# Layer 0's edge attributes: loaded by a transposing DMA, in a stack padded from 96 to 128 columns, instead of turned by TensorE and copied by ScalarE

## What was changed

The stack gets 128 columns, the last 32 zero in the edges' rows and in the rows of `w_stack`. Each chunk's [128, 128] bf16 block is brought in by a DMA that transposes on its way, straight into the buffer that the matmul reads. TensorE's turn, ScalarE's copy, their PSUM bank and two semaphores go. TensorE's stages now lag 2, 1 and 0 pairs instead of 4, 3 and 2, and ScalarE's none. The stage that makes the stack fills the padding with two more memsets, and its stores and the buffer of attributes are a third wider.

```diff
@@ -44,7 +44,7 @@
 NPAD = TILES * P
 HEADS = 8
 PARTS = 6
-STACK = PARTS * DE
+STACK = P
 STACK_BLOCKS = 8
 TOTAL_PAIRS = STEPS // 2
 BLOCK_PAIRS = 8
@@ -932,21 +932,19 @@
         hot = st.sb("hot", [P, PAIRS, 2 * P], BF16)
         index = st.sb("index", [P, PAIRS // 2, 4], I32)
         prod = st.sb("prod", [P, 2, 2, D])
-        attr = st.sb("attr", [P, PAIRS, 2, STACK], BF16)
         attr_t = st.sb("attr_t", [STACK, PAIRS, 2 * P], BF16)
         hid_t = st.sb("hid_t", [P, 2, 2, 2 * P])
         gated = st.sb("gated", [P, 2, 2, D])
         p_dst = [st.ps(f"dst{i}", [P, 2 * HM]) for i in range(2)]
         p_hid = [st.ps(f"hid{i}", [P, 4 * P]) for i in range(2)]
         p_gate = [st.ps(f"gate{i}", [P, 4 * P]) for i in range(2)]
-        p_attr = st.ps("attr_ps", [STACK, 4 * P], BF16)
         s_got = [st.sem(f"got{k}") for k in range(PAIRS)]
         s_local = [st.sem(f"local{k}") for k in range(PAIRS // 2)]
         s_attr = [st.sem(f"attr{k}") for k in range(PAIRS)]
         s_stored = [st.sem(f"stored{k}") for k in range(PAIRS)]
         s_hot_out = [st.sem(f"hot_out{k}") for k in range(PAIRS // 2)]
         s_index, s_hot, s_dst, s_sum, s_clear = (st.sem(n) for n in ("index", "hot", "dst", "sum", "clear"))
-        s_aturn, s_attr_t, s_hturn, s_hid_t = (st.sem(n) for n in ("aturn", "attr_t", "hturn", "hid_t"))
+        s_hturn, s_hid_t = st.sem("hturn"), st.sem("hid_t")
         s_gmm, s_score = st.sem("gmm"), st.sem("score")
         block = st.block()
         payload = c.payload_dram[0:STEPS * P * F].rearrange("(q p f) -> q p f", p=P, f=2 * F)
@@ -974,15 +972,15 @@
                     sp_chunk[:] = load_four(nc, SP, c.chunk_at, 2 * q, CHUNKS * P * STACK)
                 if k % 2 == 0:
                     need(sp, s_hot, q - PAIRS + 2)
-                    if messages:
-                        need(sp, s_aturn, q - PAIRS + 2)
+                    need(sp, s_dst, q - PAIRS + 2)
                     half = it * (PAIRS // 2) + k // 2
                     sp.dma_start(local[:, k // 2, :], local_rows[bass.ds(half, 1), :].to_broadcast([P, 4 * P])
                                  ).then_inc(s_local[k // 2], 16)
                 if messages:
                     for j in range(2):
                         of = c.attr_dram[bass.ds(sp_chunk[k % 2 * 2 + j], P * STACK)]
-                        sp.dma_start(attr[:, k, j, :], of.rearrange("(p d) -> p d", p=P)).then_inc(s_attr[k], 16)
+                        sp.dma_start_transpose(attr_t[:, k, j * P:(j + 1) * P], of.rearrange("(p d) -> p d", p=P)
+                                               ).then_inc(s_attr[k], 16)
 
             def store_hot(it, k):
                 if k % 2 == 1:
@@ -1023,14 +1021,6 @@
         def _(pe):
             pe_tile = []
 
-            def turn_attr(it, k):
-                q = it * PAIRS + k
-                pe.wait_ge(s_attr[k], 32 * it + 32)
-                need(pe, s_attr_t, q)
-                for j in range(2):
-                    last = nc.tensor.transpose(p_attr[:, j * P:(j + 1) * P], attr[:, k, j, :], c.ident_bf[:])
-                last.then_inc(s_aturn, 1)
-
             def pick(it, k):
                 q, s = it * PAIRS + k, k % 2
                 if k % 2 == 0:
@@ -1038,7 +1028,7 @@
                 pe.wait_ge(s_hot, q + 1)
                 need(pe, s_sum, q - 1)
                 if messages:
-                    pe.wait_ge(s_attr_t, q + 1)
+                    pe.wait_ge(s_attr[k], 32 * it + 32)
                 for j in range(2):
                     to = p_dst[s][:, j * Q:(j + 1) * Q]
                     parts = table_flat[:, bass.ds(pe_tile[k % 2 * 2 + j], 3 * Q)]
@@ -1073,19 +1063,13 @@
                 last.then_inc(s_gmm, 1)
 
             if messages:
-                skewed(pe, [(4, gate_hidden), (3, turn_hidden), (2, pick), (0, turn_attr)], 4)
+                skewed(pe, [(2, gate_hidden), (1, turn_hidden), (0, pick)], 2)
             else:
                 skewed(pe, [(0, pick)], 0)
 
         if messages:
             @block.scalar
             def _(act):
-                def keep_attr(it, k):
-                    q = it * PAIRS + k
-                    act.wait_ge(s_aturn, q + 1)
-                    need(act, s_dst, q - PAIRS + 1)
-                    nc.scalar.copy(attr_t[:, k, :], p_attr[:, 0:2 * P]).then_inc(s_attr_t, 1)
-
                 def relu_hidden(it, k):
                     q, s = it * PAIRS + k, k % 2
                     act.wait_ge(s_hturn, q + 1)
@@ -1093,7 +1077,7 @@
                     nc.scalar.activation(hid_t[:, s, :, :].rearrange("p f e -> p (f e)"), p_hid[s][:],
                                          ACT.Relu).then_inc(s_hid_t, 1)
 
-                skewed(act, [(3, relu_hidden), (3, lambda it, k: store(act, it, k)), (0, keep_attr)], 3)
+                skewed(act, [(0, relu_hidden), (0, lambda it, k: store(act, it, k))], 0)
 
         @block.vector
         def _(dve):
@@ -1845,6 +1829,10 @@
         link = linker(pool, s_w)
         v = nc.gpsimd
         v.memset(zeros[:], 0.0).then_inc(s_zero, 1)
+        v.memset(parts[:, :, :, PARTS * DE:STACK], 0.0).then_inc(s_zero, 1)
+        pool.wait_ge(s_zero, 2)
+        v.memset(c.w_stack[PARTS * DE:STACK, :], 0.0).then_inc(s_zero, 1)
+        pool.wait_ge(s_zero, 3)
         link(v.tensor_copy(w_part[:, 0, :], c.w_edge[:]))
         link(v.tensor_tensor(w_rest[:], c.w_edge[:], w_part[:, 0, :], ALU.subtract))
         link(v.tensor_copy(w_part[:, 1, :], w_rest[:]))
@@ -1857,7 +1845,7 @@
             v.tensor_tensor(part(i, 5), rest[:, i], part(i, 3), ALU.subtract).then_inc(s_low, 1)
 
     def act(act):
-        act.wait_ge(s_zero, 1)
+        act.wait_ge(s_zero, 3)
         half = behind * STACK // (2 * STACK)
         act.dma_start(c.attr_dram[E * STACK:(E + behind) * STACK].rearrange("(p d) -> p d", d=2 * STACK),
                       zeros[0:half, :]).then_inc(s_tail, 16)
```

## The program it belongs to

```python
feats = jnp.concatenate([edges, nodes[senders], nodes[receivers]], axis=-1)   # edges: [50000, 16]
h = jax.nn.relu(feats @ msg_w1 + msg_b1)                                      # [50000, 256]
h = h @ msg_w2 + msg_b2
msgs = h @ msg_w3 + msg_b3
g = jax.nn.relu(msgs @ ag_w1 + ag_b1)
g = g @ ag_w2 + ag_b2
gate = (g @ ag_w3 + ag_b3)[:, 0]
attn = segment_softmax(gate, receivers)
aggr = segment_sum(attn[:, None] * msgs, receivers)
```

## Where the time went without the edit

| what | value |
|---|---|
| time, median of 3 runs (lowest to highest) | 2485.72 us (2483.47 to 2488.36) |
| the profiled execution's own time | 2481.05 us |
| its span | 2479.1 us |
| mean granted TensorE clock | 0.766 |
| busy over the span: PE, DVE, ACT, POOL | 74%, 61%, 38%, 52% |
| the loop `edge_scores` of layer 0 | about 240 to 871 us |
| DMA queue 1 (issued by SyncE) | 179,903 packets, 146.56 MB, their time 21.4% of 16 engines' span |
| loads of attributes in the loop | 416, 24.0 KB each |
| stores of the stack (`attr_dram<-stack_parts`) | 8, 1171.9 KB each, issued by ScalarE |

### Profiler output for the unedited kernel

How to read it: one execution, slowest core, us unless ns; L and a number is a source line. 1 busy time by engine, 2 the same in 40 slices (tenths; PEclk the granted TensorE clock), 3 DMA queues, 4 the chain that set the end, 5 groups by cost and what they waited for, 6 DMA issues and landing times. The chain is left out here.

```text
span 2479.1 us, 56422 instructions
## 1 busy us (share of the span) xinstructions
PE 1840.6 (74%) x11434; PEld 1468.9 (59%) x11435; DVE 1518.5 (61%) x4702; ACT 952.7 (38%) x2663; POOL 1279.9 (52%) x1385
## 2 busy tenths in 40 slices
PE   1208999999999959998666777766657677776773
PEld 1103888888888837777525666655542565665663
DVE  3715444444444469992356777777765667777775
ACT  0223333333333338882234444444423443444442
POOL 1322666656666500002037777777723777777771
PEclk9557999999999979999787655666758555556555
DMA  2233988889888838880045555555413444444441
GB/s 65 115 126 92 241 232 230 233 233 237 230 234 235 218 120 264 264 248 1 1 126 146 146 144 144 144 142 142 135 30 107 131 132 132 132 134 133 133 125 45
DMA packets 271845, 379.50 MB, mean 153 GB/s; under 512 B 101524, under 2 KB 171624, under 8 KB 270632
## 3 DMA queue, kind: packets, MB, share of 16 engines
q0 software_dynamic: 59904, 165.79, 26.2%
q1 hardware_dynamic: 179903, 146.56, 21.4%
q10 hardware_dynamic: 31929, 65.99, 7.1%
HBM read 287.34 MB, written 90.74 MB: 153 GB/s over the span
## 5 line engine op out<-in xcount | busy, mean ns | idle before, releaser
L1245 POOL DMA_INDIRECT edge_got<-gather_dram,edge_index x832 | 805.5, 968 | 290.7 <-issue 227.0
L1308 PE MATMUL edge_sum<-edge_got,edge_sum_hot 128*128 128x136 f32 (+1 forms) x1664 | 449.5, 419 | 241.5 <-DVE edge_got L1427 186.7
L1308 PEld LDWEIGHTS edge_sum<-edge_got,edge_sum_hot 128*128 128x128 f32 x1664 | 358.5, 297 | 285.9 <-issue 271.5
L1015 POOL DMA_INDIRECT score_got<-gather_dram,score_index x416 | 393.4, 946 | 249.6 <-issue 102.3
L1266 PE MATMUL edge_dst<-sums_table,edge_pick_hot 128*128 x2496 | 337.3, 291 | 76.2 <-DVE edge_prod L1369 55.2
L1120 DVE TENSOR_TENSOR score_got<-score_dst,score_got 128x512 f32<-128x512 f32 x208 | 143.9, 692 | 345.1 <-PE score_dst L1048 335.0
L1266 PEld LDWEIGHTS edge_dst<-sums_table,edge_pick_hot 128*128 128x128 bf16 x2496 | 274.6, 132 | 127.2 <-issue 95.1
L1071 PE MATMUL score_gate<-first_wg,score_hid_t 128*128 128x128 f32 x1664 | 297.1, 301 | 0.0
L1369 DVE TENSOR_TENSOR edge_prod<-edge_dst,edge_got 128x512 f32<-128x512 f32 x208 | 143.6, 690 | 241.9 <-DMA edge_got<-gather_dram,edge_index 208.8
L1339 ACT ACTIVATE edge_away<-keep_node_row,keep_neg_local 128x128 f32<-128x128 f32 x832 | 265.1, 390 | 0.0
L1093 ACT ACTIVATE score_hid_t<-score_hid 128x512 f32<-128x512 f32 x208 | 124.2, 597 | 341.6 <-PE score_hid L1059 333.5
(11 more groups left out here) (339 smaller groups left out, 2806.6 us busy)
## 6 DMA issues: line engine op xcount, KB each, us to landing
payload_dram<-score_got ACTq DMA_DIRECT2D x208, 257.0 KB
agg_pay<-payload_dram SPq DMA_DIRECT2D x208, 257.0 KB
edge_pick_hot<-hot_dram SPq DMA_DIRECT2D x208, 128.0 KB
score_local<-local_dram SPq DMA_DIRECT2D x104, 128.0 KB
hot_dram<-score_hot SPq DMA_DIRECT2D x104, 128.0 KB
edge_got<-gather_dram,edge_index POOLq DMA_INDIRECT x832
score_attr<-attr_dram SPq DMA_DIRECT2D x416, 24.0 KB
attr_dram<-stack_parts ACTq DMA_DIRECT2D x8, 1171.9 KB
```

The costliest lines, as they stand in the source:

```text
L1015: nc.gpsimd.indirect_dma_start(got[:, k, j, :], None, c.gather_dram[layer][:, :], bass.IndirectOffsetOnAxis(ap=index[:, k // 2, k % 2 * 2 ...
L1245: nc.gpsimd.indirect_dma_start(got[:, k, j, :], None, c.gather_dram[layer][:, :], bass.IndirectOffsetOnAxis(ap=index[:, k // 2 % 6, at:at ...
L1308: last = nc.tensor.matmul(p_sum[k % 4][:, j * F:(j + 1) * F], sum_hot[:, k // 2 % 4, at * P:(at + 1) * P], got[:, k, j, D:W], start=True, ...
```

## A guess before measuring

The prediction took the DMA engines to bound layer 0's loop once loads transpose: 2485.7 us before, plus 94 us in the loop and 25 us at the stack, gives 2605 us, range 2445 to 2900.

## Measured

The kernel now needs 4.7% more time.

The changed kernel takes 2597.35 us (median of 4 runs, 2595.54 to 2611.51) against 2485.95 us before: the ratio is 1.0473, with a 95% interval of 1.0448 to 1.0498. Its profiled span is 2596.3 us, 117.2 us more than before. The experiments' ratios further down are to 21 runs of the kernel before with a median of 2488.41 us. Only the kernel with a single transposing DMA for a pair had slow runs, two of its ten, which its ratio leaves out and its median counts.

What follows compares the result with a forecast made beforehand.

Steps and rivals of the forecast that it cites:

- Slower by about 119 us, to 2605 us: Whole kernel: 94 us more in layer 0's loop and 25 us more where the stack is made; chance of slower 0.69.
- the stack's stage: Making the stack: eight stores a third wider, up to 3.7 us more each, counted as 25 us with memsets.
- The loop turns DMA bound: Layer 0's loop: transposing costs at least another 0.75 us a pair, giving 3.5 us a pair and about 94 us more.
- 48 to 57 us come back from TensorE: Layer 0's loop: two turns fewer save 0.23 to 0.28 us a pair over 208 pairs, if nothing else took over.
- The strongest way to the other side: Transposing packets cost about what plain ones do; TensorE stays the limit, loop 50 us less, stack 25 us more: 2460 us.

## Looking back

### Why the number was right and the limit was not

The main cause: SyncE needs 1.17 us for each transposing DMA that it issues, for 128 and for 256 rows alike, against 0.33 us for the plain load in its place, and 416 of them in a loop of 208 pairs turned the issuing queue into what sets the pace. With plain loads of the same blocks and all else of the change kept, the loop took 608.8 us and the kernel 2481.5 us; with the transposing ones 727.6 us and 2597.4 us. With half as many transposing DMAs, each for twice the rows, the loop took 612.9 us and the kernel 2497.6 us. The kernel before has a loop of 632.8 us.

**Slower by about 119 us, to 2605 us: the total was right.** It measured 2597 us. The loop was put at 94 us more and measured 94.8 us; the stack's stage at 25 us and measured 22.7 us. The agreement on the loop is luck, as the next two points show: another limit than the one that was priced happened to cost the same.

**"The loop turns DMA bound": wrong, and this is the step that failed.** The prediction took a transposed packet to cost a DMA engine at least twice a plain one's time, 0.75 us more a pair, and to fill the engines. Both of its factors were too high. It took 47 ns for a packet, the mean of the whole queue, where the attributes' packets of the kernel before have a mean of 17.6 ns. And with one transposing DMA for a pair a transposed packet took 24.3 ns where a plain one of the same size took 19.9 ns, which is 0.07 us more a pair. With the packets of other transfers, which got longer, it is about 0.3 us a pair, and that had nearly no effect: the same bytes transposed by half the instructions lost 4.1 us of loop against plain loads. In the changed kernel the DMA share fell from 0.88 to 0.86.

The costs of a DMA are two, what the 16 engines need to move it and what its issuer needs to start it. The prediction priced only the first. SyncE's row was never in the sum, since the page doesn't count issuing as busy. In the trace before, SyncE issued a plain load every 0.46 us and stood 200.8 us of 560 us waiting for the one-hots. That is 2.2 us of slack for each round of two pairs (92 rounds of 6.08 us), and four transposing DMAs take 4.99 us of a round where four plain ones took 1.83 us, 3.16 us more. The excess of about 1.0 us over 104 rounds is 100 us: this sum, from the trace before and the price of transposing issues, would have given the loop's 94.8 us for the right reason.

The Trainium skill, page Advanced Engine Details and Errata, section X-Bar Transpose (TRN2), says that on trn2 transposing DMAs are as fast as regular ones. For the moving of the bytes these runs come near it, with 24.3 ns against 19.9 ns in the mean of a packet, the same median of 18 ns, and 4.1 us of a loop of 612.9 us; for the issue they don't, 1.17 us against 0.33 us, and here the issue decided.

**"48 to 57 us come back from TensorE": too much by half.** The prediction took the busy time of TensorE's turns as the time that a pair gets back. With plain loads in place of the transposing ones 24.0 us of the loop came back. The turn did take TensorE's time, but it stood between the pick and the gate, where the gate has to wait for ScalarE's relu anyway. The busy times also overstate the turn: it moves the gate's start by 0.21 us a pair, not by 0.23 to 0.28. With the turn gone the wait shows: the gate's matmul starts 0.42 us after the second half of the pick, where 0.33 us would do, so 0.09 us a pair are lost again and 0.12 us are left. In the changed kernel even this was hidden, as TensorE idled 60 of 560 us.

**The stack's stage: right in cause and size.** The prediction put 25 us on eight stores a third wider that pace the stage. From the first to the last of their packets it is 110.6 us, 13.8 us for each store, where it was 87.3 us, 10.9 us each, and the kernel before with the padding alone starts the next stage 19.7 us later. The stores don't use all DMA engines: in these 110.6 us the mean number of their packets in flight is 4.3, it is five in half of the time and more in under 1%. The Trainium skill, page DMA: Bandwidth & Descriptors, section "Why a DMA increments its semaphore by 16 and not by 1", says that a DMA is spread over the largest number up to 16 that divides its outer dimensions. The stores here have 125 partitions, which by that rule is 5 engines of 16, and the trace agrees with its five packets in flight. No run here used another number of partitions.

**"The strongest way to the other side", 2460 us: not met.** It gave 50 us back in the loop if transposed packets cost about what plain ones do. They did, as above, and the time still went up. Even with no transposing at all the kernel only reached 2481.5 us, as TensorE gave back 24.0 us, half of what was claimed, and the stage of the stack took 22.7 us.

### What to carry to other kernels

Moving work from an engine to a DMA moves it to two places, the DMA engines and the queue that issues. Before the swap, lay the issuer's timeline for one round beside the round's length, and count what it waits for as the slack there is; the page's busy shares don't show it. If an issue has a fixed price, fewer and larger DMAs give it back. And an instruction taken from a busy engine returns its time only as far as the next one there doesn't wait for another engine's result.

### What the runs showed of the hardware

A transposing DMA of bf16 occupied SyncE for 1.17 us (median) both for 128 x 128 and for 256 x 128 elements, a plain one of 128 x 128 for 0.33 us. A packet of 256 bytes took 20.7 ns (two transposing DMAs for a pair) or 24.3 ns (one) transposed and 19.9 ns plain in the mean, with the same median of 18 ns. With one transposing DMA for a pair the DMA share was 1.05 where it was 0.94 with plain loads, at the same rate of about 248 GB/s, mostly as the packets of other transfers got longer (those of the gathers 295 ns instead of 250 ns), and the loop was 4.1 us longer. Stores from 125 partitions had five packets in flight for half of their time, and more in under 1% of it. The limit first showed in another load of the same queue: VectorE waited 185.2 of 560 us for indices that SyncE issued late, while nobody waited for the transposed data there.
